# Last query tile in its own program, routing tables by one-hot matmuls, Newton steps on VectorE in pairs, output reloads issued later

## What was changed

The Newton steps of the first norm move from GpSimd to VectorE and take two row tiles at a time; the key weights are loaded in two halves. Output reloads of the middle tiles are placed 9 steps later in SyncE's order. The last query tile gets its own program on each engine, which projects into eight PSUM banks, keeps its rows in SBUF instead of storing and reloading them, norms on ScalarE, and uses Silu in place of Tanh with two VectorE steps. The table of tokens and weights is a product of one-hot matrices, read from PSUM, and no longer scattered through DRAM. GpSimd issues the first loads of expert weights and token gathers in another order. The first block's tokens are transposed and copied inside the last tile's program. The diff, cut to its core:

```diff
+def rstd_columns(VE, V, Y, A):
+
+    VE.tensor_scalar(Y.bitcast(I32), V.bitcast(I32), -0.5, 1597463007.0, ALU.mult, ALU.add)
+    for _ in range(3):
+        VE.drain()
+        VE.tensor_tensor(out=A, in0=Y, in1=Y, op=ALU.mult)
+        VE.drain()
+        VE.scalar_tensor_tensor(out=A, in0=A, scalar=-0.5, in1=V, op0=ALU.mult, op1=ALU.mult)
+        VE.drain()
+        VE.scalar_tensor_tensor(out=Y, in0=A, scalar=1.5, in1=Y, op0=ALU.add, op1=ALU.mult)
...
-    GP.dma_start(out=E["WK"][:], in_=E["d_wkT"].rearrange("(c p) e -> p c e", p=128)
-                 ).then_inc(S["wk"], 16)
+    for h in range(2):
+        GP.dma_start(out=E["WK"][:, :, 512 * h:512 * h + 512],
+                     in_=E["d_wkT"].rearrange("(c p) e -> p c e", p=128)[
+                         :, :, 512 * h:512 * h + 512]).then_inc(S[f"wk{h}"], 16)
     GP.dma_start(out=E["WQ"][:], in_=E["d_wqT"].rearrange("(c p) e -> p c e", p=128)
                  ).then_inc(S["wq"], 16)
     GP.dma_start(out=E["WV"][:], in_=E["d_wvT"].rearrange("(c p) e -> p c e", p=128)
                  ).then_inc(S["wv"], 16)
 
-    def root(k):
-        i = k % 4
-        RS, NM = E["RS"][:, k:k + 1], E["NM"][:, k:k + 1]
-        GP.wait_ge(S["ag"], k + 1)
-        GP.tensor_scalar(E["NV"][:], E["MVR"][:, i, 1:2], EPS, None, ALU.add)
-        GP.drain()
-        GP.tensor_scalar(RS.bitcast(I32), E["NV"][:].bitcast(I32), -0.5, 1597463007.0,
-                         ALU.mult, ALU.add)
-        for _ in range(3):
-            GP.drain()
-            GP.tensor_tensor(out=E["NA"][:], in0=RS, in1=RS, op=ALU.mult)
-            GP.drain()
-            GP.tensor_scalar(E["N2"][:], E["NA"][:], E["NV"][:], -0.5, ALU.mult, ALU.mult)
-            GP.drain()
-            GP.tensor_scalar(RS, E["N2"][:], 1.5, RS, ALU.add, ALU.mult)
-        GP.drain()
-        GP.tensor_scalar(NM, E["MVR"][:, i, 0:1], RS, -1.0, ALU.mult, ALU.mult)
-        GP.drain().then_inc(S["st"], 1)
-
-    for k in range(32):
-        root(k)
-        if k % 2 == 1 and k // 2 < NCAST_S:
-            cast_shared(GP, E, S, k // 2)
+    for k in range(NCAST_S):
+        GP.wait_ge(S["st"], k + 1)
+        cast_shared(GP, E, S, k)
...
+            if s == 0 and p == 4:
+                TE.wait_ge(S["wk1"], 16)
...
+    def roots(k):
+
+        if k >= 32:
+            return
+        i = k % 4
+        RS = E["RS"][:, k:k + 2]
+        VE.tensor_scalar(E["NVP"][:], E["MVR"][:, i:i + 2, 1], EPS, None, ALU.add)
+        VE.drain()
+        rstd_columns(VE, E["NVP"][:], RS, E["NAP"][:])
+        VE.drain()
+        VE.scalar_tensor_tensor(out=E["NM"][:, k:k + 2], in0=E["MVR"][:, i:i + 2, 0], scalar=-1.0,
+                                in1=RS, op0=ALU.mult, op1=ALU.mult)
+        VE.drain().then_inc(S["st"], 1)
...
-            if tick == DT[52 + i] + 5:
+            if tick == DT[52 + i] + 14:
...
+def bank_2(i):
+    return (4, 5, 0, 1, 2, 3, 4, 5)[i]
+def tail_sync(nc, E, S):
+    SY = nc.sync
+    r3 = E["d_x_kv"].rearrange("(r p) d -> r p d", p=128)
+    x3 = E["x2s"].rearrange("(r p) d -> r p d", p=128)
+    o3 = E["out_d"].rearrange("(r p) d -> r p d", p=128)
+    ws = E["wsb"].rearrange("(s p k) d -> s p (k d)", p=128, k=2)
+    def weights(k):
+        r = 42 + k
+        SY.dma_start(out=E["RING"][:, r % 3, :], in_=ws[k]).then_inc(S["ring"][r % 3], 16)
+    def rows(j):
+        SY.wait_ge(S["tn"], j + 1)
+        SY.dma_start(out=x3[12 + j], in_=E["XLT"][:, j, :]).then_inc(S["xst"], 16)
+    SY.wait_ge(S["pv"], 1024)
+    for j in range(4):
+        SY.dma_start(out=E["XYT"][:, j, :], in_=r3[12 + j]).then_inc(S["xr"][j], 16)
+    SY.dma_start(out=E["iota"][:], in_=E["d_iota"][:]).then_inc(S["io"], 16)
+    rows(0)
+    rows(1)
+    SY.wait_ge(S["to"], 8)
+    weights(3)
+    weights(4)
+    rows(2)
+    rows(3)
+    for k in range(5, 13):
+        SY.wait_ge(S["hw"], 4 * (k - 5) + 4)
+        weights(k)
+    SY.wait_ge(S["o2"], 4)
+    weights(13)
+    for i in range(8):
+        h, j = divmod(i, 4)
+        SY.wait_ge(S["y2"], i + 1)
+        SY.dma_start(out=o3[12 + j][:, 512 * h:512 * h + 512],
+                     in_=E["XYT"][:, j, 512 * h:512 * h + 512]).then_inc(S["of"][j], 16)
+def tail_pe(nc, E, S):
+    TE = nc.tensor
+    PS = E["PS"]
+    def weights(k):
+        r = 42 + k
+        TE.wait_ge(S["ring"][r % 3], 16 * (r // 3 + 1))
+        return E["RING"][:, r % 3, :]
+    def project(j, h):
+        for c in range(8):
+            TE.matmul(PS[:, 2 * j + h, :], E["HDS"][:, c, 128 * j:128 * j + 128],
+                      Wo[h][:, 512 * c:512 * c + 512], start=(c == 0), stop=False)
+        TE.matmul(PS[:, 2 * j + h, :], E["onesb"][0:32, :], E["LR"][0:32, h, :], start=False,
+                  stop=True).then_inc(S["to"], 1)
+    def transposes(j):
+        TE.wait_ge(S["tn"], j + 1)
+        for h in range(2):
+            for c in range(4):
+                dc = 4 * h + c
+                mm = TE.transpose(PS[:, 2 * j + h, 128 * c:128 * c + 128],
+                                  E["XLT"][:, j, 128 * dc:128 * dc + 128], E["identf"][:])
+            mm.then_inc(S["tt"], 1)
+    def router(j):
+        TE.wait_ge(S["t3"], 2 * j + 2 if j < 2 else j + 3)
+        if j >= 2:
+            TE.wait_ge(S["t2"], j - 1)
+        for dc in range(8):
+            mm = TE.matmul(PS[:, 2 * j, 0:8], E["X32T"][:, j, dc, :], E["wr32"][:, dc, :],
+                           start=(dc == 0), stop=(dc == 7))
+        mm.then_inc(S["tr"], 1)
+    TE.wait_ge(S["hd"], 32)
+    TE.wait_ge(S["free"], 3 * NU)
+    Wo = weights(0), weights(1)
+    for j in range(4):
+        project(j, 0)
+        project(j, 1)
+    transposes(0)
+    transposes(1)
+    router(0)
+    router(1)
+    transposes(2)
+    transposes(3)
+    router(2)
+    router(3)
+    for hc in range(16):
+        W = weights(2 + hc // 2).rearrange("p (c k h) -> p c k h", c=8, k=2)
+        o = 128 * (hc % 2)
+        if hc < 3:
+            TE.wait_ge(S["tg"], hc + 1)
+        else:
+            TE.wait_ge(S["hx"], hc - 2)
+        for k in range(2):
+            for dc in range(8):
+                mm = TE.matmul(PS[:, (2 * hc + k) % 6, :], W[:, dc, k, o:o + 128],
+                               E["XL2T"][:, dc, :], start=(dc == 0), stop=(dc == 7))
+            mm.then_inc(S["hw"], 1)
+        if hc == 2:
+            route_pe(nc, E, S)
+        if hc == 9:
+            TE.wait_ge(S["oh"], 1)
+            for i in range(32):
+                mm = TE.matmul(PS[:, 6, 0:2 * NB], E["OHA"][:, i, :],
+                               E["OHB"][:, i].rearrange("p w b -> p (w b)"),
+                               start=(i == 0), stop=(i == 31))
+            mm.then_inc(S["ohp"], 1)
+    TE.wait_ge(S["hx"], 16)
+    for h in range(2):
+        Wa, Wb = weights(10 + 2 * h), weights(11 + 2 * h)
+        for j in range(4):
+            i = 4 * h + j
+            if i >= 6:
+                TE.wait_ge(S["y2"], i - 5)
+            for hc in range(16):
+                W = Wa if hc < 8 else Wb
+                o = 512 * (hc % 8)
+                mm = TE.matmul(PS[:, bank_2(i), :], E["HT"][:, hc, 128 * j:128 * j + 128],
+                               W[:, o:o + 512], start=(hc == 0), stop=(hc == 15))
+            mm.then_inc(S["o2"], 1)
+            if i == 3:
+                expert_tokens(nc, E, S, 0)
+def tail_act(nc, E, S):
+    AC = nc.scalar
+    PS = E["PS"]
+    def norm(j):
+        AC.wait_ge(S["tx"], j // 2 + 1)
+        AC.activation(E["XLT"][:, j, :], E["XYT"][:, j, :], AF.Identity,
+                      bias=E["RS"][:, 4 + j:5 + j],
+                      scale=E["RS"][:, j:j + 1]).then_inc(S["tn"], 1)
+    def columns(j, h):
+        AC.wait_ge(S["tt"], 2 * j + h + 1)
+        ps = PS[:, 2 * j + h, :].rearrange("p (c q) -> p c q", c=4)
+        AC.activation(E["X32T"][:, j, 4 * h:4 * h + 4, :], ps, AF.Copy)
+        AC.activation(E["XL2T"][:, 4 * h:4 * h + 4, 128 * j:128 * j + 128], ps,
+                      AF.Copy).then_inc(S["t3"], 1)
+    for b in range(4):
+        AC.wait_ge(S["out"][b], 16 * 2 * 3)
+    norm(0)
+    norm(1)
+    for j in range(2):
+        columns(j, 0)
+        columns(j, 1)
+    norm(2)
+    norm(3)
+    columns(2, 0)
+    columns(3, 0)
+    for hc in range(16):
+        AC.wait_ge(S["hw"], 2 * hc + 1)
+        if hc >= 2:
+            AC.wait_ge(S["hx"], hc - 1)
+        AC.activation(E[f"TH{hc % 2}"][:], PS[:, (2 * hc) % 6, :],
+                      AF.Silu).then_inc(S["hs"], 1)
+        if hc == 2:
+            AC.wait_ge(S["mb"], 2)
+            AC.activation(E["E12"][:], E["E12"][:], AF.Exp).then_inc(S["e12"], 1)
+def tail_dve(nc, E, S):
+    VE = nc.vector
+    PS = E["PS"]
+    def evac_o(j, h):
+        xy = E["XYT"][:, j, 512 * h:512 * h + 512]
+        VE.wait_ge(S["to"], 2 * j + h + 1)
+        VE.wait_ge(S["xr"][j], 16)
+        VE.scalar_tensor_tensor(out=xy, in0=xy, scalar=E["R1"][:, 12 + j:13 + j],
+                                in1=PS[:, 2 * j + h, :], op0=ALU.mult, op1=ALU.add)
+        VE.drain()
```

(206 more changed lines are left out.)

85 lines of the change are left out of this document (23 added, 62 removed), and 3 rows, old and new, of the table at.

## The computation

```python
x = x + attention(layernorm(x))          # 16 heads of 64, attention adds its own input and b_o
x = x + ffn(layernorm(x))

def attention(x):
    q, k, v = split(x @ w_qkv.T + b_qkv)
    a = softmax((q @ k.T) / 32)
    return (a @ v) @ w_o.T + b_o + x

def ffn(x):                              # 8 experts, the best 2 for each token, one shared expert
    logits = (x @ Wr) / 32
    idx = top_k(logits + rb, 2)
    w = softmax(logits[idx])
    out = sum(w[e] * ((x @ W1[e]) * silu(x @ W3[e])) @ W2[e] for e in idx)
    return out + ((x @ Ws1) * silu(x @ Ws3)) @ Ws2
```

## The kernel as it stood

| | before |
|---|---|
| time, median of 3 runs | 3045.02 us (3044.52 to 3327.4) |
| time of the profiled execution | 3055.83 us |
| its span, slowest core (core 1) | 3054.3 us |
| spans of the 8 cores | 2987.7 to 3054.3 us |
| PE busy | 2648.7 us (87%) |
| ACT busy | 1403.2 us (46%) |
| DVE busy | 942.2 us (31%) |
| POOL busy | 516.1 us (17%) |
| mean granted TensorE clock, core 1 | 0.950 |
| DMA mean rate | 129 GB/s |

### One profiled run, no edit

One profiled execution on the slowest core, in us unless ns is written; L12 is line 12 of the kernel. 1 busy time (PEld: TensorE's weight loads), 2 busy tenths in 40 slices (PEclk: granted clock), 3 DMA queues, 4 the chain that ended last, 5 costly groups with the idle time before them and its releaser, 6 DMA issues.

```text
span 3054.3 us, 39786 instructions; the slowest of 8 cores (2987.7 to 3054.3 us)
## 1 busy us (share of the span) xinstructions
PE 2648.7 (87%) x12764; PEld 1070.4 (35%) x12764; DVE 942.2 (31%) x1578; ACT 1403.2 (46%) x1485; POOL 516.1 (17%) x846
## 2 busy tenths in 40 slices
PE   0599988999999789998899988855999999979997
PEld 0244332222433223332233322412444444434443
DVE  0234751242534225332253324511222122212111
ACT  0233329999788667887778874000111111111111
POOL 1322300000000000000000000132333333323331
PEclk9899999999999989999989998867999999989999
DMA  7445367666878788778221122556276475392262
GB/s 141 102 122 126 88 107 143 114 112 123 176 137 144 144 170 182 130 142 150 104 101 39 50 95 94 176 169 237 39 197 200 103 213 117 77 312 36 35 197 32
DMA packets 94483, 395.23 MB, mean 129 GB/s; under 512 B 36512, under 2 KB 45120, under 8 KB 76672
## 3 DMA queue, kind: packets, MB, share of 16 engines
q0 software_dynamic: 54384, 265.75, 43.1%
q1 hardware_dynamic: 38080, 126.41, 13.0%
q10 hardware_dynamic: 1824, 0.53, 0.1%
HBM read 852.05 MB, written 165.75 MB: 333 GB/s over the span
## 4 chain that ended last, share of the span: by engine, by line
PE 75%; DMA 10%; issue 6%; DVE 4%; DVEq 2%; POOLq 1%; POOL 0%; ACT 0%; SPq 0%; ACTq 0%
PE PS L748 17%; PE PS L734 10%; PE PS L1509 8%; PE PS L1530 7%; PE PS L1524 7%; PE PS L703 7%; DMA XBG<-x2s,TOKW 6%; PE PS L382 5%; PE PS L716 3%; PE PS L394 3%; DMA out<-YB 2%; PE PS L646 2%; DMA RING<-wsb 1%; DVEq L984 1%; PE PS L1503 1%
## 5 line engine op out<-in xcount | busy, mean ns | idle before, releaser
L837 ACT ACTIVATE PT<-PS,NEGG 128x1024 bf16<-128x1024 f32 x1024 | 1112.8, 1127 | 281.4 <-PE PS L736 217.9
L748 PE MATMUL PS<-PT,VA 128*65 128x512 bf16 x2048 | 649.9, 400 | 28.3 <-DVE RL L978 27.4
L1573 ACT ACTIVATE SILH<-PS 128x512 bf16<-128x512 f32 x156 | 93.2, 597 | 800.8 <-PE PS L1524 759.7
L734 PE MATMUL PS<-QF,KF 64*128 64x512 bf16 x1024 | 400.3, 391 | 21.5 <-ACT PT L837 7.8
L736 PE MATMUL PS<-QF,KF 64*128 64x512 bf16 x1024 | 403.5, 394 | 0.0
L1509 PE MATMUL PS<-W2S,HTB 128*128 128x512 bf16 x1248 | 290.6, 387 | 26.6 <-DVE HTB L1596 25.8
L703 PE MATMUL PS<-XL2T,RING 128*128 128x512 bf16 x1024 | 287.7, 386 | 28.0 <-issue 27.7
L1524 PE MATMUL PS<-W13S,XBT 128*128 128x512 bf16 x1248 | 294.8, 379 | 1.1 <-DVE XBT L1588 1.1
L1530 PE MATMUL PS<-W13S,XBT 128*128 128x512 bf16 x1248 | 294.8, 379 | 0.0
L1605 DVE TENSOR_TENSOR SILH<-PS,SILH 128x512 bf16<-128x512 f32 x156 | 107.9, 692 | 596.9 <-PE PS L1530 498.8
L1410 POOL DMA_INDIRECT W13S<-w13b,IDX x156 | 156.3, 1002 | 721.5 <-DVEq L1383 521.7
(11 more groups left out here) (160 smaller groups left out, 2275.3 us busy)
## 6 DMA issues: line engine op xcount, KB each, us to landing
w13b<-w13f POOLq DMA_DIRECT2D x64, 1024.0 KB, 9.5
RING<-wsb SPq DMA_DIRECT2D x56, 1024.0 KB, 7.5
w2b<-w2f POOLq DMA_DIRECT2D x32, 1024.0 KB, 12.0
XT<-x_kv SPq DMA_DIRECT2D x32, 512.0 KB, 4.5
wsb<-wsf POOLq DMA_DIRECT2D x14, 1024.0 KB, 9.0
XY<-x_kv SPq DMA_DIRECT2D x16, 512.0 KB, 8.6
yscr<-XY SPq DMA_DIRECT2D x16, 512.0 KB, 7.3
x2s<-XL SPq DMA_DIRECT2D x16, 512.0 KB, 4.0
```

Source lines behind the costliest of these rows:

```text
L734: TE.matmul(PS[:, b, :], E["KF"][0:64, p, 128 * j:128 * j + 128], E["QF"][0:64, P % 2, :], start=True, stop=True, tile_position=(0, 0))
L748: mm = TE.matmul(PS[0:65, 4 + a, :], E["VA"][:, j, o:o + 65], E["PT"][:, g % 3, 512 * a:512 * a + 512], start=(j == 0), stop=(j == 31))
L837: AC.activation(E["PT"][:, g % 3, :], PS[:, 2 * (g % 2):2 * (g % 2) + 2, :].rearrange("p a q -> p (a q)"), AF.Exp, bias=E["NEGG"][:, P:P + ...
```

## Measured

New time over old: 0.9549, so faster.

The changed kernel takes 2915.34 us (median of 10 runs) beside 3046.36 us for the kernel before in the same runs: a ratio of 0.9549, 95% interval 0.9518 to 0.9580. That is 131 us by the medians and 137 us by the ratio (0.0451 x 3046). Some executions are longer because a die ran at a lower clock; the ratio leaves them out, the medians count them. The forecast was 2940 us with a range of 2885 to 2990 us.

The account below looks back on a forecast made before the run. The prediction took TensorE to bound the long middle and to be starved at the two ends and the handover. Its terms, 40 + 14 + 25 + 30 + 5 - 10 = 104 us less, took 3045 to about 2940 us, range 2885 to 2990 us.

Parts of the forecast that it names:

- the start: Start of the kernel: Newton steps on VectorE and an early half of the key weights take back 40 of 87.6 us.
- the handover: Handover to the experts: second token gather issued before most expert weights, ending TensorE's 33.2 us wait; minus 30 us.
- split key weights: Start of the kernel: splitting the key weight load allows an early half; counted within the 40 us there.
- Projection and norm of the last tile: Last query tile: eight PSUM banks and copies shared by VectorE and ScalarE shorten 48.0 us; minus 14 us.
- The scatters: Shared hidden stage: removing 32 small scatters on GpSimd returns nearly all of 27.7 us of issue stalls; minus 25 us.
- The one-hot table: Table of tokens and weights: adds 32 float32 matmuls at an estimated 0.3 us each; plus 10 us.
- The later reloads: Second shared product in the middle: later output reloads act on its 44.4 us wait for ring weights; minus 5 us.
- The counterweight: Handover: early expert weights crowd out the ring loads and give the 30 us back; slower overall had chance 0.03.
- worst case: Whole kernel: start gains only 10 us, handover's 30 us lost, hidden stage stalls 55 us; about 3056 us, slower 0.03.

## Afterwards

### Why the prediction was right, and where its sizes were off

The forecast was 104 us less and 2940 us; measured were 131 us less by the medians and 2915.34 us, within the range of 2885 to 2990 us. Two misses in opposite directions partly cancelled, which is luck: the start was taken 21 us too small and the handover to the experts 11 us too large. The main cause is the start: with only the Newton steps moved from GpSimd to VectorE, the kernel before took 61 us less (ratio 0.9801, interval 0.9766 to 0.9837), nearly half of the whole. On each core TensorE had waited 86 to 94 us for the normalized rows, because GpSimd, which computed the inverse roots for them, stood in a drain until its own transfers had landed; with that part alone TensorE waited about 16 us.

- **The start, forecast at 40 us, is 61 us.** The step that failed is the one that took back only "about half" of the 87.6 us because the query and value weights arrive late. They hardly held anything up: with the roots alone moved, TensorE waited 7 to 9 us for the key weights and at most 4 us each for the query and value weights; in the changed kernel it waited 4 to 7 us for the query weights and for neither of the others. First matmuls of attention came 54.5 us earlier (452.4 to 397.9 us, mean of the cores), and the long middle got 10.7 us shorter as well, which the forecast had no term for: its waits for ring weights fell from 39.3 to 30.4 us (means). The forecast put the 46.1 us ahead of the first root, behind GpSimd's weight loads; they lie inside it, at its first drain, which ended within 0.3 us of the landing of GpSimd's own transfers (value weights landed at 55.1 us, next instruction at 55.37 us). The same drain stood again behind nine of the copies that followed, 6 to 11 us each, which the forecast had not seen.
- **The split key weights** were counted into the same 40 us. In the changed kernel the key projection starts 7.6 us earlier than with the roots alone and one load, but attention starts at the same 397.9 us. No run had the split by itself.
- **Projection and norm of the last tile, forecast at 14 us, are 10 to 14 us:** 47.9 us fell to 34.3 to 37.8 us. The forecast wrote two thirds of 48.0 us, which would be 16 us less, and counted 14.
- **The scatters, forecast at 25 us, are 33 us in the changed kernel** (interval 14 to 51 us, so the size isn't clearly off). With them put back the time rose by 33 us and the hidden stage, the shared expert's first product in the last tile, by some 40 us on die 0, from 72 to 76 to 113 to 117 us, while die 1 stayed at 73 us. The forecast counted only the 27.7 us in which TensorE had waited between matmuls. It left out that TensorE's granted clock fell with it: from 1.00 (2.4 GHz) while it was busy to 0.50 (1.2 GHz) once it stood between matmuls. And it took for a property of all cores what hits one die.
- **The kernel before would have gained less by it.** There the hidden stage took 90 to 97 us on die 0 and 60 to 68 us on die 1. But die 1 then waited 30 to 37 us for the ring weights of the second product, die 0 6 to 11 us, and die 1 ended only 17 us earlier (medians 3023.1 and 3040.0 us). An estimate from these two dies is about 17 us for removing the scatters alone from the kernel before. That die 1 waited because SyncE issued the last ring load behind reloads and stores of output rows is read from its chain; in the changed kernel, which reloads none, the wait is 12.6 to 16.3 us. No run has either by itself on the kernel before.
- **The one-hot table, forecast to cost 10 us, costs 7.1 us** of TensorE in the chain (64 recorded matmuls, 0.11 us each, where the forecast took 32 at 0.3 us).
- **The handover, forecast at 30 us, is 19 us** with the second gather of tokens alone moved ahead of the expert weights (ratio 0.9938, interval 0.9915 to 0.9960). The wait of 33.2 us went as forecast. What the step left out is that the megabytes behind it have still to come: 3 to 8 us of waits for W13, the first weights of an expert, appeared, and gathers waited later.
- **The later reloads, forecast at 5 us, are 8 us** when moved alone (ratio 0.9973, interval 0.9954 to 0.9991); the waits for ring weights in the middle fell from 39.3 to 29.8 us (means).
- **The counterweight was real but small.** The forecast's worst case had the early expert weights crowd out the ring loads. They do: the second product waited 12.6 to 16.3 us for its weights, and with 6 MB of expert weights held back 5.7 to 6.5 us. The time didn't change (0.9538 beside 0.9549), as waits for those expert weights came instead.

Roots, gather and reloads together on the kernel before gave 0.9701 (interval 0.9654 to 0.9749), 91 us, against 88 us for the three apart. The last tile's program makes up the other 46 us (29 to 64 us by the intervals). Taken out last, the scatters are 33 us of it; projection and norm are 10 to 14 us, and the one-hot table takes 7 us back: 36 to 40 us. With the 17 us estimated for them in the kernel before, 22 to 26 us are left for Silu in place of Tanh, the rows kept in SBUF and the new order of SyncE, which weren't run by themselves. The profiles speak for the smaller share: the die without a long hidden stage had a median of 2934.1 us with the three parts and 2884.8 us in the changed kernel, 49 us less, with no such stage to lose (one profile of each, on chips that may differ).

### What to carry to other kernels

Keep short arithmetic with drains away from an engine that also starts transfers: on GpSimd each drain that met a transfer of its own came back only when that had landed, and the first root, 12 small instructions, took until 59 us into the kernel. By the Trainium skill, "DMA: Bandwidth & Descriptors", section "SWDGE vs HWDGE vs iDMA", a transfer that casts can only be issued from GpSimd. The copies here read float32 and write bfloat16, so it is the arithmetic that has to move; no run here tried the transfers elsewhere. A small transfer that is needed soon goes ahead of the megabytes that are needed later, but count it at the wait it removes less what those megabytes then cost: 19 of 33 us here. And build small tables on chip: 32 scatters of 128 rows of 8 bytes cost 33 us in the changed kernel; 7 us of matmuls, with a few steps of VectorE beside the shared expert, replaced them. Look at both dies before a stall on one is priced: a core without it may stand at the next wait instead, as die 1 did for 30 to 37 us.

### What the runs showed of the hardware that was not expected

- GpSimd's drain spans its outstanding transfers: 46.3 us for the longest of ten, and each ended 0.05 to 0.2 us behind the landing. No run took away the drain alone.
- While 32 scatters of 8-byte rows ran and shortly behind them, TensorE on cores 1 and 3 of the kernel before issued single matmuls 1.5 to 3.6 us apart, with no wait on anything that the profile shows, at a granted clock of 0.50 (1.2 GHz); just ahead it had been busy at 1.00. On cores 0 and 2 the same stretch shows 9 and 1 us of such gaps and then one wait of 21 and 30 us put down to VectorE's last product. Cores of the other die ran the same program at full pace. In five profiles with scatters it was die 0, in one, on another chip, it was die 1. DMA engines were no busier on the slow die (share 0.57 against 0.65 over the hidden stage, with the scatters put back into the changed kernel). Why TensorE's issue suffers, and why on one die, stays open.

The windows of core 1 of the kernel before, 10 us ahead of this stretch and 5 us in it (window, its length, busy us and count of each engine, granted clock, DMA share, GB/s):

```profile
1975.00:1985.00 10.00, 9.88 (x46) 4.41 (x45) 1.38 (x2) 0.60 (x1) 7.84 (x9) 1.00 1.02 293
...
2000.00:2005.00 5.00, 1.17 (x2) 0.10 (x1) 0.64 (x1) 0.00 (x0) 3.92 (x5) 0.50 0.51 146
```

TensorE runs 46 matmuls in the first and 2 in the second, while GpSimd issues at the same pace in both.

- Gains in stages far apart added up within the interval, 2.99% together (2.5 to 3.5) against 2.88% apart (roots, gather and reloads), although all of them move the weight copies against the rest.
